# Expert blocks of 32 rows in a fused attention and mixture-of-experts kernel

**Profiler page.** The page is one execution under the profiler, slowest core; times in us unless marked ns, Lnnn a source line. Parts: engine busy times, 40 slices in busy tenths (PEclk is TensorE's granted clock), DMA queues, the critical chain, the costliest instruction groups (busy, mean ns, idle before and its releaser), DMA issues.

```text
span 381.9 us, 8720 instructions
## 1 busy us (share of the span) xinstructions
PE 311.5 (82%) x2859; PEld 196.5 (51%) x2860; DVE 226.9 (59%) x548; ACT 167.4 (44%) x322; POOL 173.6 (45%) x225
## 2 busy tenths in 40 slices
PE   2888879989787876539157999999999999999980
PEld 2766557757575544318122555555555555555550
DVE  2478937787698987654774444555545555544410
ACT  2345775866757765213421333333433334443330
POOL 4026436282748633220044266665565655456411
PEclk9999999999999989555568999999999999999996
DMA  8917057195390300000164235444434445444310
GB/s 246 206 46 232 6 202 253 42 312 215 95 344 6 112 3 1 2 0 0 47 198 161 71 97 109 110 119 123 104 98 98 108 108 135 120 100 97 85 23 0
DMA packets 26104, 42.32 MB, mean 111 GB/s; under 512 B 2902, under 2 KB 20188, under 8 KB 26076
## 3 DMA queue, kind: packets, MB, share of 16 engines
q0 software_dynamic: 7680, 17.92, 19.4%
q10 hardware_dynamic: 10544, 16.78, 13.0%
q1 hardware_dynamic: 7852, 7.26, 7.0%
HBM read 37.71 MB, written 4.75 MB: 111 GB/s over the span
## 4 chain that ended last, share of the span: by engine, by line
PE 62%; DVE 21%; issue 5%; ACT 5%; DMA 2%; POOL 2%; POOLq 0%; ACTq 0%; DVEq 0%; SPq 0%
PE score_banks L936 19%; PE bank_o L959 18%; PE bank_p L599 7%; PE bank_tr L599 4%; PE bank_o L733 3%; PE score_banks L691 2%; PE bank_k L880 2%; DVE rmax L1018 2%; DVE probs L1025 2%; ACT ziT L1436 2%; DMA ctx_sb<-in_ctx 1%; DVE kb L1011 1%; PE bank_v L641 1%; DVE amax L1123 1%; DVE zi L1137 1%
## 5 line engine op out<-in xcount | busy, mean ns | idle before, releaser
L1436 ACT ACTIVATE x_sb<-w_sb 128x1024 f32 x40 | 42.3, 1059 | 111.8 <-PE bank_o L962 100.9
L936 PE MATMUL score_banks<-w_sb,wproj 128*64 x160 | 74.6, 610 | 1.3 <-DVE wproj L1379 0.8
L939 PE MATMUL score_banks<-xr,wproj 128*64 128x512 f32 x160 | 74.6, 610 | 0.0
L959 PE MATMUL bank_o<-w_sb,pT 128*64 x320 | 72.4, 379 | 0.9 <-issue 0.9
L962 PE MATMUL bank_o<-x_sb,pT 128*64 128x256 f32 x320 | 72.4, 379 | 0.0
L1365 DVE TENSOR_TENSOR probs<-score_banks,b_rows 128x512 f32<-128x512 f32 x40 | 27.7, 692 | 55.7 <-PE score_banks L939 55.7
L584 POOL DMA_INDIRECT out<-wproj,target_i x20 | 32.2, 1609 | 61.8 <-DVE wproj L1389 45.9
L959 PEld LDWEIGHTS bank_o<-w_sb,pT 128*64 128x64 f32 x320 | 43.8, 137 | 32.0 <-issue 11.9
L962 PEld LDWEIGHTS bank_o<-x_sb,pT 128*64 128x64 f32 x320 | 43.8, 137 | 0.0
L599 PE MATMUL bank_p<-ident,probs 128*128 128x128 f32 x288 | 43.7, 287 | 0.0
L936 PEld LDWEIGHTS score_banks<-w_sb,wproj 128*64 128x64 f32 x160 | 20.6, 139 | 40.2 <-issue 40.2
(11 more groups left out here) (226 smaller groups left out, 559.6 us busy)
## 6 DMA issues: line engine op xcount, KB each, us to landing
w_sb<-in_L_ffn_w ACTq DMA_DIRECT2D x15, 1024.0 KB, 7.5
rows<-xr SPq DMA_DIRECT2D x1, 1056.0 KB, 5.5
ctx_sb<-in_ctx SPq DMA_DIRECT2D x16, 64.0 KB, 3.5
w_sb<-in_L_ffn_w SPq DMA_DIRECT2D x1, 1024.0 KB, 7.5
out<-x_sb SPq DMA_DIRECT2D x1, 1024.0 KB, 7.7
x_sb<-in_x SPq DMA_DIRECT2D x1, 640.0 KB, 6.4
wproj<-rows,source_i POOLq DMA_INDIRECT x20, 2.9
b_rows<-in_L_ffn_b,slot_e_i POOLq DMA_INDIRECT x20, 4.4
```

Source lines behind the costliest of these rows:

```text
L936: pe.matmul(bank_s[half][0:BLOCK, :], xgT[:, k, 0:BLOCK], w1_sb[:, at(e, 1), k, cols].rearrange("p e f -> p (e f)"), start=(k == 0), stop= ...
L939: last = pe.matmul(bank_s[half][BLOCK:P, :], xgT[:, k, BLOCK:P], w1_lane[:, k, cols], start=(k == 0), stop=(k == KC - 1))
L959: pe.matmul(bank_o[0:BLOCK, 0:D], gT[:, c, 0:BLOCK], w2_sb[:, at(e, 1), c, :].rearrange("p e d -> p (e d)"), start=(c == 0), stop=(c == FC ...
L1436: return act.activation(dst, src, ACT.Copy)
```

**Old kernel.**

| | us |
|---|---|
| median of 3 runs | 387.07 (384.98 to 387.65) |
| the profiled execution, its own time | 383.67 |
| its span in the trace | 381.9 |
| TensorE matmuls, busy | 311.5 (82% of the span) |
| VectorE, busy | 226.9 (59%) |
| ScalarE, busy | 167.4 (44%) |
| GpSimd, busy | 173.6 (45%) |
| one indirect scatter on GpSimd (L584), mean of 20 | 1.61 |
| mean granted TensorE clock, share of full speed | 0.924 |

**Reference program.**

```python
xn = (x - mu) * rsqrt(var + LN_EPS) * gamma + beta
probs = softmax(einsum('bld,de->ble', xn, gate_w))
w, idx = top_k(probs, 2)
w = w / sum(w)
cw = sum(w[..., None] * one_hot(idx, E), axis=2)
h = gelu(einsum('bld,edh->eblh', xn, w1) + b1, approximate=False)     # w1: 8 x 256 x 1024
out_e = einsum('eblh,ehd->ebld', h, w2) + b2                          # w2: 8 x 1024 x 256
output = einsum('ble,ebld->bld', cw, out_e) + x
...
x = x + cross(_layernorm(x), ctx)
x = x + quantised_attention(_layernorm(x))
x = x + ffn(_layernorm(x))
```

**Modification.** A block has 32 rows, a tile has four blocks, and there are 18 tiles. The weights of three of the four blocks are copied for each tile. To make room for the copies, buffers of the attention stage lie in one arena, which the copies use later. The first six token tiles are normalised, gated and stored while attention drains; GpSimd computes the gate weights from the difference of the two best logits. The output bias comes by four broadcast DMAs on SyncE's queue. A token whose two choices share a tile and a place is handled by two scatters for each tile: the matmul that inverts the placement codes such a token, and the second scatter waits for the first.

```diff
-BLOCK = 64
+BLOCK = 32
 LANES = P // BLOCK
 TILES = -(-((TOPK * TOK - E) // BLOCK + E) // LANES)
+EARLY = 6
...
+            def out_bias(j, par):
+                experts = [sp.value_load(tile_e[0:1, b, at(j, 1)], min_val=0, max_val=E - 1) for b in range(LANES)]
+                after(sp, y_sum, j - 1)
+                for b, e in enumerate(experts):
+                    sp.dma_start(b2_rows[BLOCK * b:BLOCK * b + BLOCK, par, :],
+                                 b2[at(e, 1), :].rearrange("e d -> (e d)").partition_broadcast(BLOCK)).then_inc(b2_ready[par], 16)
...
+            def scatter(j, k):
+
                 par = j % 2
-                pool.wait_ge(y_ready, j + 1)
-                if j >= 1:
-
-                    pool.wait_ge(y_added[1 - par], 16 * ((j + 1) // 2))
-                pool.indirect_dma_start(out_rows, bass.IndirectOffsetOnAxis(ap=target_i[:, j:j + 1], axis=0),
+                if k == 1:
+                    pool.wait_ge(y_added[par], 32 * (j // 2) + 16)
+                elif j >= 1:
+                    pool.wait_ge(y_added[1 - par], 32 * ((j - 1) // 2) + 16)
+                pool.indirect_dma_start(out_rows, bass.IndirectOffsetOnAxis(ap=target_i[:, k, j:j + 1], axis=0),
                                         y_sb[:, par, :], None, bounds_check=TOK - 1, oob_is_err=False,
                                         compute_op=ALU.add).then_inc(y_added[par], 16)
 
+            pool.wait_ge(base_stored, 16 * 3)
+            for j in range(TILES):
+                pool.wait_ge(y_ready, j + 1)
+                scatter(j, 0)
                 if j + 4 < TILES:
                     gather(j + 4)
                 if j + 3 < TILES:
                     hidden_bias(j + 3)
-                if j + 2 < TILES:
-                    out_bias(j + 2)
+                scatter(j, 1)
...
                         pe.matmul(bank_s[half][0:BLOCK, :], xgT[:, k, 0:BLOCK],
                                   w1_sb[:, at(e, 1), k, cols].rearrange("p e f -> p (e f)"),
                                   start=(k == 0), stop=(k == KC - 1))
-                        last = pe.matmul(bank_s[half][BLOCK:P, :], xgT[:, k, BLOCK:P], w1_lane[:, k, cols],
-                                         start=(k == 0), stop=(k == KC - 1))
+                        for b in range(1, LANES):
+                            rows_ = slice(BLOCK * b, BLOCK * b + BLOCK)
+                            last = pe.matmul(bank_s[half][rows_, :], xgT[:, k, rows_], w1_lane[b - 1][:, k, cols],
+                                             start=(k == 0), stop=(k == KC - 1))
                     last.then_inc(up_done, 1)
...
                         pe.matmul(bank_o[0:BLOCK, 0:D], gT[:, c, 0:BLOCK],
                                   w2_sb[:, at(e, 1), c, :].rearrange("p e d -> p (e d)"),
                                   start=(c == 0), stop=(c == FC - 1))
-                        last = pe.matmul(bank_o[BLOCK:P, 0:D], gT[:, c, BLOCK:P], w2_lane[:, c, :],
-                                         start=(c == 0), stop=(c == FC - 1))
+                        for b in range(1, LANES):
+                            rows_ = slice(BLOCK * b, BLOCK * b + BLOCK)
+                            last = pe.matmul(bank_o[rows_, 0:D], gT[:, c, rows_], w2_lane[b - 1][:, c, :],
+                                             start=(c == 0), stop=(c == FC - 1))
                     last.then_inc(down_done, 1)
...
+                if i == LAST:
+                    pe.wait_ge(st.vbd_ready, LAST)
+                    own_out_transposes(adds)
+                    gate_transposes(0)
+                    gate_transposes(1)
...
+            for u in range(EARLY, T):
+                late_row(u)
+            dve.wait_ge(tables_ready, TABLES)
+            for lo, hi in ((0, EARLY), (EARLY, T)):
+                dve.wait_ge(logit_done, hi)
+                for k in range(TOPK):
+                    best(k, lo, hi)
+                    chosen(k, lo, hi)
+                both(lo, hi)
...
-            for n in range(N):
-                last = dve.tensor_scalar(place_oh[:, n, :], place_no[:], flat_slot[:, n:n + 1], None, ALU.is_equal)
-                if n % 4 == 3:
-                    last.then_inc(places_ready, 1)
+            dve.wait_ge(place_ready, 1)
+            for n in range(0, N, 4):
+                dve.tensor_tensor(place_oh[:, n:n + 4, :], place_no[:].unsqueeze(1).to_broadcast([P, 4, P]),
+                                  flat_slot[:, n:n + 4].unsqueeze(2).to_broadcast([P, 4, P]),
+                                  ALU.is_equal).then_inc(places_ready, 1)
...
+            def lane_weights(j, g, experts):
+
                 after(dve, up_done, 2 * j + g - 1)
                 cols = slice(g * 512, g * 512 + 512)
-                dve.tensor_copy(w1_lane[:, :, cols],
-                                w1_sb[:, at(e, 1), :, cols].rearrange("p e k f -> p (e k) f")).then_inc(w1_copied, 1)
+                for b in range(LANES - 1, 0, -1):
+                    last = dve.tensor_copy(w1_lane[b - 1][:, :, cols],
+                                           w1_sb[:, at(experts[b - 1], 1), :, cols].rearrange("p e k f -> p (e k) f"))
+                last.then_inc(w1_copied, 1)
...
                     j = 2 * r + par
+                    if more:
+                        experts = lane_experts(j + 2)
+                        lane_weights(j + 2, 0, experts)
                     if more or par == 0:
                         hidden(j + 1, 1 - par, r + par)
                     if more:
-                        lane_weights(j + 2, 0)
-                        lane_weights(j + 2, 1)
                         rows_transposed(j + 2)
+                        lane_weights(j + 2, 1, experts)
                     weighted(j, par, r)
...
+            def lane_weights(j, g, experts):
+
+                after(act, down_done, 2 * j + g - 1)
+                for b in range(LANES - 1, 0, -1):
+                    last = copy(w2_lane[b - 1][:, 4 * g:4 * g + 4, :],
+                                w2_sb[:, at(experts[b - 1], 1), 4 * g:4 * g + 4, :].rearrange("p e c d -> p (e c) d"))
+                last.then_inc(w2_copied, 1)
...
             with act.Fori(1, TILES) as j:
-                lane_weights(j)
+                experts = lane_experts(j)
+                lane_weights(j, 0, experts)
                 gelus(j)
+                lane_weights(j, 1, experts)
```

More of the change, by code:

```diff
@@ L146, in sem, with shared @@
             return stack.enter_context(nc.semaphore(name))
+        arena = sb("arena", [P, 8256])
+        taken = [0]
+        def shared(*dims, dt=F32):
+            n = int(np.prod(dims)) // (1 if dt == F32 else 2)
+            a = arena[:, taken[0]:taken[0] + n]
+            taken[0] += n
+            names = "abcdef"[:len(dims)]
+            a = a if dt == F32 else a.bitcast(dt)
+            return a if len(dims) == 1 else a.rearrange(f"p ({' '.join(names)}) -> p {' '.join(names)}", **dict(zip(names, dims)))
         w1_sb = sb("w1_sb", [P, E, KC, FF])
@@ L162, in program @@
         qk_scale = sb("qk_scale", [P, 1])
[L163 to L166, removed]
+        bo_row = shared(D)
+        g_row = shared(4, D)
+        gamma_row = shared(D)
+        beta_row = shared(D)
         gate_sb = sb("gate_sb", [P, KC, E])
@@ L203, in program @@
         rinv = sb("rinv", [P, PAIRS, 2])
[L204 to L206 removed]
+        o_sb = shared(D)
+        own_o = shared(D)
+        oT = shared(KC, P)
         bias_rows = oT[0:3 * KC, 0, :]
[L208 to L210 removed]
+        z = shared(3, D)
+        zi = shared(3, D, dt=BF16)
+        ziT = shared(3, KC, P, dt=BF16)
         amax = sb("amax", [P, 3])
@@ L233, in program @@
         b2_rows = ctx_sb
[L235 to L238, removed]
+        lane_space = [xr[:].rearrange("p t r -> p (t r)")[:, 0:KC * FF]] + [arena[:, n:n + KC * FF] for n in (0, KC * FF)]
+        w1_lane = [a.rearrange("p (k f) -> p k f", k=KC) for a in lane_space]
+        lane_space = [x_sb[:].rearrange("p t d -> p (t d)")] + [arena[:, n:n + FC * D] for n in (2 * KC * FF, 3 * KC * FF)]
+        w2_lane = [a.rearrange("p (c d) -> p c d", d=D) for a in lane_space]
+        others = kb[:].rearrange("p k o s -> p (k o s)")[:, 2 * D - T * E:2 * D].rearrange("p (t e) -> p t e", e=E)
+        cw = reuse(2, T, E)
+        share = reuse(3, T)
+        third_bias = sb("third_bias", [P, 2, T])
+        gate_cols = (oT[:].rearrange("p a b -> p (a b)"), qT[:].rearrange("p a b -> p (a b)"))
         eq = reuse(T, E)
@@ L353, in _, with store_base, store_rows @@
             sp.dma_start(w2_sb[:, E - 1], w2[E - 1].rearrange("(c p) d -> p c d", p=P)).then_inc(w_ready, 16)
[L355 to L363, removed]
+            def store_base(lo, hi):
+                sp.wait_ge(base_ready, hi)
+                sp.dma_start(out_rows[lo * P:hi * P].rearrange("(t p) d -> p t d", p=P), x_sb[:, lo:hi]).then_inc(base_stored, 16)
+            def store_rows(lo, hi, part):
+                sp.wait_ge(row_ready, min(hi, EARLY))
```

(222 more changed lines are left out.)

225 lines of the change are left out of this document (106 added, 119 removed).

**Effect.** Change in run time: -3.4%.

The change takes 372.25 us (372.11 to 372.66, 4 runs) where the kernel before took 386.02 us (382.68 to 387.65, 4 runs): a ratio of 0.966, with a 95% interval of 0.959 to 0.973. The profiled execution of the change took 372.66 us, with a span of 370.9 us, against 383.67 and 381.9 us before. The profiled execution before was one of the faster ones, so the span shows 11.0 us of the 13.8 us between the medians. Of six later executions of the change three had a lower granted clock and took about 377.7 us; every ratio here leaves such slow executions out. The 11.0 us split at two marks: the start of the first up product (rows times w1), and the sum of the last tile's down product (times w2) with its output bias.

A forecast was written before the change was run, and what follows sets the result against it. TensorE was taken to set the expert stage's pace at 8.28 us a tile, the other engines keeping up. The sum was 387.1 - 16.6 - 12 + 7 = 365.5 us, predicted as 366 us, range 355 to 380.

The forecast's parts named there:

- 16.6 us from two tiles fewer: Expert stage: packing slots in 32-row blocks leaves 18 tiles instead of 20, saving 2 x 8.28 = 16.6 us.
- 12 us from gating in the drain and a shorter routing chain: Before the first expert product: early gating of six token tiles, and some 3 us from choice and placement, save 12 us.
- 7 us given back at the edges: Costs set against the savings: a longer first fill, a fuller drain and a second scatter at the end, 7 us together.
- Four 32-column matmuls run side by side: Expert products: four run together as two 64-column ones do now, started about 53 ns apart, 0.21 us for four.
- the strongest rival: Expert stage: four lanes run two by two, up and down products double (6.8 us a tile), near 488 us; slower 0.11.
- TensorE keeps its pace of 8.28 us a tile: Expert stage: TensorE still sets the pace; VectorE's 4.2 us of copies plus some 3 us of other work fit beside it.
- ScalarE fits, barely: Expert stage: ScalarE's six copies and two Gelus cost 7.5 us a tile, barely within 8.28 us.
- a fuller drain: While attention drains: the work moved there costs time, a part of the 7 us, with no size of its own.
- The longer end: End of kernel: a second scatter waits for the first to land, a part of the 7 us.
- A longer first fill: Start of the expert stage: 1.4 us more of copies in each half, a part of the 7 us.

**Why the prediction was right, and which term was not.**

The forecast was 366 us in a range of 355 to 380; 372.25 us was measured. The sum behind it was 16.6 us from two tiles fewer, 12 us from gating in the drain and a shorter routing chain, and 7 us given back at the edges: 21.6 us in all, from 387.1 us. The medians fell by 13.8 us, the spans of the profiled executions by 11.0 us. The range held although its largest term nearly vanished. That is in part luck: with 3 us in place of 16.6 and the rest of the sum unchanged, the forecast would have been 379 us, just under the range's end of 380.

The main cause of the measured gain is the earlier start of the expert stage: the first expert matmul starts at 190.0 instead of 201.2 us. These 11.2 us are as much as the whole profiled span shrank by (11.0 us); the stage behind gave 2.7 us, and the end took 2.9 us back. With every part of the change kept but the block size, at 64 rows and 20 tiles, the kernel took 370.27 us, 0.971 of the kernel before, no different from the change's 0.966 (0.959 to 0.973).

**Four 32-column matmuls run side by side: right.** They start within 0.03 us of each other, and the next four 0.43 us later (271.64 and 272.07 us in the trace), as two 64-column ones did before. Had they run two by two, which was the strongest rival, the forecast was near 488 us. The Trainium skill, TensorEngine Tiling (Array Packing), section When to Use Tiling, gives a left operand of 32 columns fourfold column tiling; the trace agrees (0.43 us for four, as for two before), in float32 and with a moving operand of its own for each of the four.

**TensorE keeps its pace of 8.28 us a tile, since VectorE's and ScalarE's work fits beside it: wrong for VectorE, and this is the step that failed.** The sum for VectorE, 4.2 us of copies and some 3 us of the rest, was right as a sum of busy times (6.9 us). It left out the three reads of expert numbers into registers, which the profile doesn't count as busy; they take 2.16 us a tile. With them VectorE needs 9.0 to 9.6 us a tile, over TensorE's 8.28. With the reads replaced by constants on VectorE alone, the tile fell to 8.27 us and the kernel to 358.72 us; with all reads kept and one of the three w1 copies of each half left out (1.4 us a tile), it took 358.10 us. Some 2 us of either gain lie before the first sum, 1.7 us of them in a first up product (the first tile's rows times w1) that ran at a higher granted clock; the rest is the pace. So the term of 16.6 us measured 2.7 us from the first expert matmul to the last tile's sum, and nothing against the same kernel with blocks of 64 rows.

**ScalarE fits, barely: right.** Without ScalarE's own register reads the kernel took 374.33 us and its tiles kept the change's mean of 8.91 us; without VectorE's reads but with its own, ScalarE followed at 8.27 us a tile, idle for 1.50 us of it.

**12 us from gating and routing, less a fuller drain: right in size.** The last logits end 8.4 us earlier though attention's last product comes 1.95 us later; choosing and placing save some 2.8 us more, and 11.2 us arrive at the first expert matmul, or 13.2 us without the later end of attention. These are marks in the two traces; no run separates the parts.

**The longer end: right.** From the last tile's sum to the end it takes 12.9 instead of 10.0 us. In the chain of waits at the end of the kernel after, the first scatter's landing, which the second waits for, stands with 2.72 us:

```profile
358.50 0.36 DVE wproj L1521
...
359.63 2.72 DMA out<-wproj,target_i
...
362.89 1.78 POOLq L140
```

**A longer first fill: not seen.** From the first expert matmul to the first sum it takes 16.6 us, against 16.3 us in the kernel before; the first up product ran at the same average granted clock in both (0.67) and took 5.15 and 5.16 us. With blocks of 64 rows the fill took 13.6 us, but there that product ran at the full clock (3.5 us). Most of the other 1.3 us is the first sum, which stands 1.1 us behind VectorE's copies after its down product has ended. The three costs for which 7 us were set down, drain, fill and end, come to 1.95, 0.3 and 2.9 us: 5.2 us.

**What to carry to other kernels.**

Before a new load is put on an engine that stands beside the pace setter, count the whole ring of that engine: its instructions, and the register reads, branches and address work between them, which the busy share does not show (the ring is all that the engine does for one tile before it starts on the next). VectorE was busy for 101 of 151 us (67%) in the stage it set the pace of. A cut in the number of tiles is worth its tile time only if the engines that feed the tile have that much slack left. Where such a ring is over by about 1 us, it need not be the forgotten piece that goes: here 2.16 us of reads or 1.4 us of copies taken out each brought the pace back. Smaller pieces were not tried.

**What was not expected of the hardware.**

One read of a number from memory into a VectorE register cost 0.72 us here (three in 2.16 us), as much as a copy of 128 x 1024 floats (0.71 us). The same three reads on ScalarE fit into a gap of 1.50 us (in the run without VectorE's reads), less than VectorE's three take; how far they overlap with the copy before them was not isolated.

The first up product of the expert stage took 5.15 us at an average granted clock of 0.67 before and after the change, and 3.5 us at the full clock in the runs without VectorE's reads, with one w1 copy fewer and with blocks of 64 rows. A difference of 1.7 us between such runs is therefore not the edit's own work on that product; why the clock differed was not isolated.
